# The eigenvalue's last product and quotient in the drain of the graph stage, the scaled matrix at the head of the recurrent stage

**Profiler page.** The page is one execution under the profiler, slowest core; times in us unless marked ns, Lnnn a source line. Parts: engine busy times, 40 slices in busy tenths (PEclk is TensorE's granted clock), DMA queues, the critical chain, the costliest instruction groups (busy, mean ns, idle before and its releaser), DMA issues.

```text
span 881.8 us, 17563 instructions
## 1 busy us (share of the span) xinstructions
PE 788.9 (89%) x6039; PEld 632.6 (72%) x6039; DVE 674.8 (77%) x1536; ACT 605.1 (69%) x1236; POOL 336.4 (38%) x382
## 2 busy tenths in 40 slices
PE   4999969899999889996479999999999999987993
PEld 4999957677788767775346777777777777765662
DVE  6799858977777886667437888888888888883565
ACT  1677749966656455653357888888888888774675
POOL 5378700000000340005232555555555555534666
PEclk9999989999999999998689999999999999996998
DMA  8000000000000000001000000000000000000012
GB/s 321 2 2 1 1 1 1 0 1 1 0 1 1 1 0 1 1 0 55 0 1 2 2 2 1 0 0 0 0 0 0 0 0 0 1 2 1 25 73 96
DMA packets 5959, 13.15 MB, mean 15 GB/s; under 512 B 913, under 2 KB 2194, under 8 KB 5650
## 3 DMA queue, kind: packets, MB, share of 16 engines
q1 hardware_dynamic: 5906, 12.47, 3.9%
HBM read 8.28 MB, written 4.19 MB: 14 GB/s over the span
## 4 chain that ended last, share of the span: by engine, by line
PE 17%; POOL 12%; issue 8%; ACT 7%; DVE 5%; ACTq 1%; POOLq 0%; DVEq 0%
POOL z L1146 4%; ACT z L1257 4%; DVE probT L1413 2%; PE ps L1607 2%; POOL z L1148 2%; PE ps L1569 2%; PE ps L1741 2%; POOL x L1148 2%; POOL rs L1137 2%; PE ps L1562 2%; PE ps L1574 2%; PE ps L1571 2%; PE ps L1620 2%; PE ps L1544 1%; PE ps L1731 1%
## 5 line engine op out<-in xcount | busy, mean ns | idle before, releaser
L752 PE MATMUL ps<-Hhi,WX 128*128 128x512 f32 (+2 forms) x460 | 153.1, 398 | 10.6 <-ACT go_l L796 5.7
L752 PEld LDWEIGHTS ps<-Hhi,WX 128*128 128x128 f32 x460 | 87.4, 190 | 35.7 <-ACT go_l L796 12.2
L1276 ACT ACTIVATE prob<-ps,negmax 128x256 f32<-128x256 f32 x256 | 100.1, 481 | 17.5 <-PE ps L1607 9.1
L796 ACT ACTIVATE l_room<-ps,bias 128x512 f32<-128x512 f32 (+2 forms) x98 | 65.9, 673 | 64.8 <-PE ps L752 62.6
L861 POOL TENSOR_TENSOR Hsum<-Hhi,Hlo 128x512 f32<-128x512 f32 x12 | 18.6, 1574 | 201.5 <-DVE Hlo L849 201.5
L752 PE MATMUL ps<-Hlo,WX 128*128 128x512 f32 (+2 forms) x230 | 90.7, 394 | 0.0
L1413 DVE TENSOR_TENSOR probT<-ps,probT 128x512 f16<-128x512 f32 x128 | 82.2, 682 | 9.4 <-ACT probT L1285 8.1
L1285 ACT ACTIVATE probT<-ps 128x512 f16<-128x512 f32 x128 | 69.7, 601 | 27.6 <-PE ps L1607 27.6
L752 PE MATMUL ps<-hhi_l,WH 128*128 128x512 f32 (+2 forms) x256 | 75.2, 396 | 7.1 <-DVE hhi_l L847 7.1
L1405 DVE TENSOR_REDUCE negmax<-ps 128x4 f32<-128x1024 f32 x64 | 77.8, 1215 | 4.3 <-PE ps L1596 4.0
L1607 PE MATMUL ps<-ident,prob 128*128 128x128 f32 x512 | 69.8, 280 | 1.6 <-DVE probT L1413 1.6
(11 more groups left out here) (208 smaller groups left out, 2122.2 us busy)
## 6 DMA issues: line engine op xcount, KB each, us to landing
X<-in_x SPq DMA_DIRECT2D x8, 512.0 KB, 8.4
out<-res SPq DMA_DIRECT2D x16, 256.0 KB, 2.0
W_raw<-in_Wih SPq DMA_DIRECT2D x1, 1024.0 KB, 12.0
W_raw<-in_Whh SPq DMA_DIRECT2D x1, 1024.0 KB, 12.9
l_room<-in_rows SPq DMA_DIRECT2D x1, 576.0 KB, 3.3
adjT<-in_adjT SPq DMA_DIRECT2D x1, 256.0 KB, 2.8
adj_sb<-in_adj SPq DMA_DIRECT2D x1, 256.0 KB, 4.1
l_room<-in_W SPq DMA_DIRECT2D x2, 128.0 KB, 3.6
```

Source lines behind the costliest of these rows:

```text
L752: return nc.tensor.matmul(ps[:, 4 * L + g, 0:N], W[:, w, p - 1, g * P:(g + 1) * P], v, start=start, stop=stop)
L796: a = nc.scalar.activation(buf[dst[g]][:, L, 0:N], ps[:, 4 * L + g, 0:N], ACT.Tanh if g == G else ACT.Sigmoid, bias=bias[:, 4 * (p - 1) + ...
L1276: last = nc.scalar.activation(prob[:, s % 2, h, :], scores(s)[:, h, :], ACT.Exp, bias=negmax[:, s % 2, h:h + 1])
```

**Timings so far.**

| What | Before |
|---|---|
| time, median of 3 runs (lowest, highest) | 885.59 us (885.43, 886.72) |
| the profiled execution's own time, its span | 883.63 us, 881.8 us |
| busy PE, DVE, ACT, POOL | 788.9, 674.8, 605.1, 336.4 us |
| 401 to 410 us: busy PE, DVE, ACT, POOL; granted PE clock | 7.98, 5.19, 2.28, 3.41 us; 0.81 |
| 410 to 421 us: the same | 6.01, 10.86, 4.74, 10.14 us; 0.76 |
| 421 to 428 us: the same | 0.00, 4.94, 1.73, 2.12 us; 0.50 |
| 120 to 124 us: the same | 2.08, 2.45, 1.51, 0.00 us; 1.00 |
| 124 to 128 us: the same | 0.20, 2.40, 1.06, 0.00 us; 0.69 |

**Reference program.**

```python
h = jnp.maximum(_layernorm(x, axis=-1), 0.0)
x = x + _L0_gnn_ref(h, adj, ...)      # two graph convolutions, then LSTM windows of 1 to 4 steps
h = jnp.maximum(_layernorm(x, axis=-1), 0.0)
x = x + _L1_gnn_ref(h, adj, adj, ...)

# in _L1_gnn_ref:
eig = jnp.linalg.eigvalsh(L)
lam_max = eig[-1] + 1e-08
L_norm = 2.0 * L / lam_max - jnp.eye(N, dtype=L.dtype)
xp = jnp.einsum('mn,bnf->bmf', L_norm, x)
...                                   # layernorm, masked attention, MLP
```

**Change tried.** The product S M is issued by TensorE in the last turn of the graph stage's loop, ahead of the last bound product and of the last unit's second weight product. VectorE takes the first sum (`rayleigh`) ahead of `scale_of_v` and of the last `take_y1`; the second sum, over the squares of M, is the last `sum_squares` of ScalarE, which ran before as well with its result unused, and now goes to `quotient`. The product over partitions follows the last weight product, and VectorE divides (`eigenvalue`) behind the last `take_y1`. The reciprocal `v_scale`, the reciprocal of the eigenvalue and LT are made by VectorE at the head of the recurrent stage. All of this leaves the transposing stage; the second sum over M on VectorE goes away.

```diff
                         dve.wait_ge(v_scaled, 1)
                         nc.vector.tensor_scalar(v_unscale[:], x1_bound_c[:], 1.0 / F16_TOP, LEAST, ALU.mult,
                                                 ALU.max).then_inc(v_scaled, 1)
-                        dve.wait_ge(v_scaled, 2)
-                        nc.vector.reciprocal(v_scale[:], v_unscale[:]).then_inc(v_scaled, 1)
+
+                    def rayleigh():
+                        dve.wait_ge(sq_mm.sem, sq_mm.done(SQUARINGS))
+                        nc.vector.tensor_tensor_reduce(u32[:].rearrange("p a b -> p (a b)"),
+                                                       M[:].rearrange("p a b -> p (a b)"), ps[:, PS_SQ, :], 1.0, 0.0,
+                                                       ALU.mult, ALU.add, quotient[:, 0:1]).then_inc(eig, 1)
+
+                    def eigenvalue():
+                        dve.wait_ge(eig, 9)
+                        nc.vector.reciprocal(lam[:, 0:1], ps[:, PS_TR, 1:2]).then_inc(eig, 1)
+                        dve.wait_ge(eig, 10)
+                        nc.vector.tensor_tensor(lam[:, 1:2], ps[:, PS_TR, 0:1], lam[:, 0:1], ALU.mult).then_inc(eig, 1)
 
                     def trace_of(n):
                         dve.wait_ge(tr_mm.sem, tr_mm.done(n))
...
 
                     for t in range(UNITS + 2):
                         if t == UNITS + 1:
+                            rayleigh()
                             scale_of_v()
                         if t >= 2:
                             take_y1(t - 2)
+                        if t == UNITS + 1:
+                            eigenvalue()
                         if t < UNITS:
                             trace_of(t)
                             if t + 1 < UNITS:
...
 
                     def sum_squares(n):
                         act.wait_ge(tr_mm.sem, tr_mm.done(n - 1))
-                        nc.scalar.activation(sq_junk[:], M[:], ACT.Square, accum_out=squares[:]).then_inc(sum_sq.sem, 1)
+                        total = squares[:] if n < SQUARINGS else quotient[:, 1:2]
+                        nc.scalar.activation(sq_junk[:], M[:], ACT.Square, accum_out=total).then_inc(sum_sq.sem, 1)
 
                     def make_m(n):
                         act.wait_ge(tr_used.sem, tr_used.done(n))
...
                             nc.tensor.matmul(ps[:, PS_ROW, 0:1], x1_bound[:, 0, :], ones[0:1, 0:1], start=True,
                                              stop=True).then_inc(column_mm, 1)
                         if t == UNITS:
+                            pe.wait_ge(m_made.sem, m_made.done(SQUARINGS - 1))
+                            pe_product(pe, S, sq_mm.sem, 1)
                             pe.wait_ge(terms_made, 2)
                             nc.tensor.matmul(ps[:, PS_ROW, P:P + D], ones[:], Wv_bound, start=True,
                                              stop=True).then_inc(bound_mm, 1)
                         if t >= 1:
                             weights1(t - 1)
-                    pe.wait_ge(sum_sq.sem, sum_sq.done(UNITS))
+                    pe.wait_ge(sum_sq.sem, sum_sq.done(SQUARINGS))
+                    pe.wait_ge(eig, 8)
+                    nc.tensor.matmul(ps[:, PS_TR, 0:2], ones[:], quotient[:], start=True, stop=True).then_inc(eig, 1)
 
 
         with ExitStack() as ctx:
...
                     for L in range(LANES):
                         for c in (terms, cell_made, h_made, h_hi, h_lo):
                             c[L].start(dve)
+                    nc.vector.reciprocal(v_scale[:], v_unscale[:])
+                    nc.vector.tensor_scalar(lam[:, 1:2], lam[:, 1:2], 1e-8, 0.5, ALU.add, ALU.mult).then_inc(lt_made, 1)
+                    dve.wait_ge(lt_made, 1)
+                    nc.vector.reciprocal(lam[:, 2:3], lam[:, 1:2]).then_inc(lt_made, 1)
+                    dve.wait_ge(lt_made, 2)
+                    nc.vector.scalar_tensor_tensor(LT[:], adjT[:], lam[:, 2:3], ident2[:], ALU.mult,
+                                                   ALU.subtract).then_inc(lt_made, 1)
+                    dve.wait_ge(lt_made, 3)
 
                     def cell(L, n):
                         t = STEPS[n][3]
...
 
         with ExitStack() as ctx:
             turned = sb("turned", [P, 2, UT, D], F32, ctx)
-            eig_junk = sb("ray_junk", [P, 2, T], F32, ctx)
-            quotient = sb("quotient", [P, 2], F32, ctx)
-            lam = sb("lam", [P, 3], F32, ctx)
-            lt_made = sem("lt_made")
             h_turned = count("h_turned")
             copied = count("copied")
             x_added = count("x_added")
...
                         for k in range(UT):
                             nc.vector.bn_stats(bn[:, unit * UT + k, :], X[:, unit * UT + k, :]).then_inc(bn_made, 1)
 
-                    def quotients():
-                        dve.wait_ge(sq_mm.sem, sq_mm.done(SQUARINGS))
-                        nc.vector.tensor_tensor_reduce(eig_junk[:].rearrange("p a b -> p (a b)"),
-                                                       M[:].rearrange("p a b -> p (a b)"), ps[:, PS_SQ, :], 1.0, 0.0,
-                                                       ALU.mult, ALU.add, quotient[:, 0:1]).then_inc(eig, 1)
-                        dve.wait_ge(eig, 8)
-                        nc.vector.tensor_tensor_reduce(eig_junk[:], M[:], M[:], 1.0, 0.0, ALU.mult, ALU.add,
-                                                       quotient[:, 1:2]).then_inc(eig, 1)
-
-                    def make_lt():
-                        dve.wait_ge(eig, 10)
-                        nc.vector.reciprocal(lam[:, 0:1], ps[:, PS_TR, 1:2]).then_inc(eig, 1)
-                        dve.wait_ge(eig, 11)
-                        nc.vector.tensor_tensor(lam[:, 1:2], ps[:, PS_TR, 0:1], lam[:, 0:1], ALU.mult).then_inc(eig, 1)
-                        dve.wait_ge(eig, 12)
-                        nc.vector.tensor_scalar(lam[:, 1:2], lam[:, 1:2], 1e-8, 0.5, ALU.add, ALU.mult).then_inc(eig, 1)
-                        dve.wait_ge(eig, 13)
-                        nc.vector.reciprocal(lam[:, 2:3], lam[:, 1:2]).then_inc(eig, 1)
-                        dve.wait_ge(eig, 14)
-                        nc.vector.scalar_tensor_tensor(LT[:], adjT[:], lam[:, 2:3], ident2[:], ALU.mult,
-                                                       ALU.subtract).then_inc(lt_made, 1)
-
                     nc.vector.tensor_scalar(maskb[:], adj_sb[:], 0.0, MASKED, ALU.is_le, ALU.mult)
                     nc.vector.tensor_copy(identb[:], ident)
                     for unit in range(UNITS):
...
                             add_x(unit)
                         if unit > 0:
                             moments_x(unit - 1)
-                        if unit == 1:
-                            quotients()
-                        if unit == 4:
-                            make_lt()
                     moments_x(UNITS - 1)
                     dve.wait_ge(bn_made, TILES)
                     layernorm_stats(dve, None, 1)
-                    dve.wait_ge(lt_made, 1)
 
                 @block.scalar
                 def _(act):
...
                                                        h.rearrange("p t o -> p (t o)"), ident)
                         last.then_inc(h_turned.sem, 1)
 
-                    turn(0)
-                    pe.wait_ge(m_made.sem, m_made.done(SQUARINGS - 1))
-                    pe_product(pe, S, sq_mm.sem, 1)
-                    for unit in range(1, UNITS):
+                    for unit in range(UNITS):
                         turn(unit)
-                        if unit == 3:
-                            pe.wait_ge(eig, 9)
-                            nc.tensor.matmul(ps[:, PS_TR, 0:2], ones[:], quotient[:], start=True,
-                                             stop=True).then_inc(eig, 1)
         lstm_ctx.close()
 
 
```

More of the change, by code:

```diff
@@ L132, in build @@
         v_unscale = sb("v_unscale", [P, 1])
+        lam = sb("lam", [P, 3])
+        lt_made = sem("lt_made")
         mo0 = sb("mo0", [P, CHUNKS, 6, CHUNK])
@@ L271, in build @@
             y1 = sb("y1", [P, UB, T], F32, ctx)
+            quotient = sb("quotient", [P, 2], F32, ctx)
             g1be1, x1_bound = (l1_room[0:1, 2 * n * D:2 * (n + 1) * D].rearrange("p (n d) -> p n d", d=D)
```

**After the run.** The edit hardly moved the run time (-0.39%).

| What | Before | After |
|---|---|---|
| median of 22 runs each (lowest, highest) | 885.47 us (880.73, 887.93) | 881.71 us (877.46, 885.10) |
| ratio of the times, 95% interval | | 0.9961 [0.9947, 0.9975] |
| the profiled execution's own time, its span | 883.63, 881.8 us | 877.93, 876.1 us |

The ratio is worth 885.47 x 0.0039 = 3.5 us, between 2.2 and 4.7 us: faster (the medians alone differ by 3.8 us). The two profiled executions differ by more than that, 5.7 us of span, and the profiled execution after is one of the shortest of its 22, so the traces have to be cut into stages before anything is read from them. A and H are split into a high and a low part for the products; `A_lo` and `Hlo` are the low parts, made by VectorE.

A forecast was written before the change was run, and what follows sets the result against it. The transposing stage was taken as bound by GpSimd's twelve adds, with VectorE's moments just behind, both waiting for TensorE's unit 1. 885.6 - 3.7 (transposing stage) + 0.7 (drain) = 882.6 us, 8 in 10 between 881.0 and 884.6 us.

The forecast's parts named there:

- GpSimd's start: Transposing stage: without the product's 3.47 us on TensorE, unit 1 is turned, and GpSimd's adds can start, about 3.0 us sooner.
- VectorE's relief: Transposing stage: VectorE, losing sums, small steps and LT, no longer holds back the add freeing TensorE's bank; about 0.7 us gained.
- The two sums: Transposing stage: part of the work VectorE loses, 0.69 us and as much again, within the 0.7 us gain.
- The drain: End of graph stage: VectorE's first sum, 0.69 us, delays the last take_y1; about 0.7 us lost.
- The product costs nothing there: Drain: product at full clock, 1.89 us, against TensorE's 1.92 us idle waiting for A_lo; costs TensorE next to nothing.
- The reciprocal that left: Drain: the reciprocal that leaves VectorE gives back 0.1 us.
- The division fits: Drain: VectorE's division fits in the time while ScalarE makes the last Hhi.
- The head of the recurrent stage: VectorE idles 5.85 us until the first cell; reciprocals and LT need about 2 us of it, so free.
- The sum: Whole kernel: 885.6 - 3.7 (transposing stage) + 0.7 (drain) = 882.6 us, 0.34% faster.

**Why the prediction was right.**

The forecast was 882.6 us, 0.34% under before, with a range of 881.0 to 884.6 us; measured were 881.71 us and 0.39% (0.25 to 0.53%). The larger part of the mechanism was right; two terms were mis-sized, and one of them was priced on the wrong engine. The main cause of the gain is that the eigenvalue's work left the head of the transposing stage, where TensorE's product kept GpSimd's chain of twelve adds from starting. That stage went from 22.59 to 18.51 us, by 4.08 us, and of these 2.62 us are the product: put back alone, unused, it brings the stage to 21.13 us (and the median of ten runs from 881.02 to 883.57 us, with overlapping times). The other 1.46 us are work that left VectorE.

- **GpSimd's start, forecast 3.0 us sooner:** right in mechanism, a little large. The first add starts 2.66 us instead of 5.25 us behind the first transposes, 2.59 us sooner. The product's record of 3.5 us overlaps at its ends with the transposes of units 0 and 1, so the delay that it makes is shorter than the record.
- **VectorE's relief, forecast 0.7 us:** this term was mis-sized; it is 1.46 us, the difference between the stage before and with the product alone put back. The forecast counted what VectorE's delay of the add of unit 8 costs GpSimd, whose adds paused for 0.85 us because the PSUM bank came free late. The traces show another path: in the kernel before VectorE itself sets the end of the stage, busy for 14.55 of the last 14.73 us. The small operations and LT took 1.97 us there, and about 0.5 us of it VectorE would else have waited for GpSimd. With both sums and LT put back, without the product, GpSimd did not pause at all, and from its first add the stage still took 17.80 instead of 15.85 us. Of the 1.46 us, 0.88 us come back with the product, the small operations and an LT that reads PSUM and so does not wait for GpSimd. The remaining 0.58 us go with LT's wait: LT reads two tensors from SBUF, and beside GpSimd's adds it took 1.29 us, at the head of the recurrent stage 0.75 us. The two sums, which the forecast named too, were worth next to nothing: VectorE idled 1.16 us behind them.
- **The drain, forecast 0.7 us lost:** mis-sized the other way, 0.42 us. The product costs nothing there, as forecast (TensorE's idle time of 1.92 us shrank to 0.18 us). With product, sum and division left out of the drain it was 0.62 us shorter: so much does the first sum of 0.69 us cost on VectorE, since operations on it overlap at their ends in the rows. The reciprocal that left is worth 0.20 us, not 0.1 us. The division fits, as forecast: it ends at 123.93 us, and VectorE then still waits 0.85 us for ScalarE's last Hhi.
- **The head of the recurrent stage, forecast free:** right. The reciprocals and LT run from 127.06 to 128.26 us, 1.2 us and not 2 us, and VectorE then idles 3.45 us more before the first cell, which comes 4.38 us behind the first product, 4.33 us before.
- **The sum:** -4.08 + 0.42 = -3.7 us by the first pair of traces, against -3.5 us [-4.7, -2.2] by the times and -3.0 us forecast. Both mis-sized terms made the forecast gain too small, by 0.8 and 0.3 us, and the 0.4 us by which GpSimd's start was over-sized took a part of that back. That the errors partly cancelled was luck.

The rest of the 5.7 us between the two profiled spans is not the change: 2.2 us were there at the last split of A already, and in a second trace of the changed kernel they were not. What moves the first 120 us by up to 2.9 us between executions (the last split of A starts at 119.6 to 122.5 us over all traces) stays open.

**What to carry to other kernels.**

Work that nobody needs soon is cheap where its engine waits for another one, and dear at the head of a pipeline that fills: 1.89 us of TensorE at full clock in a drain cost nothing, and the same product cost 2.6 us between the first two units of the next stage. Before work is put beside a chain of GpSimd, look whether VectorE's operation reads two SBUF tensors: one operand in PSUM, or another stage, takes it out of GpSimd's way. Before a relief is priced, look which engine works without a wait up to the end of the stage: here it was VectorE, though the pause stood in GpSimd's rows. Where two traces differ by more than the change can explain, cut both into stages from landmark to landmark, and take a second trace of the same kernel before the difference is explained.

**What the hardware showed that was not expected.**

- An operation of VectorE with two SBUF operands can wait for many of GpSimd's, not only for the one under way. LT, 0.75 us alone, took 1.28 to 1.33 us beside the adds in four traces (both of the kernel before, and two with all of VectorE's work put back but not the product), and 6.21 and 6.19 us in the two traces with product and LT back, until GpSimd had finished five adds and run out of work; the transposing stage took 28.3 us. The place of the issue does not tell them apart: LT was issued 5.51 us behind GpSimd's first add in both long cases, and 5.54 and 5.48 us behind it in the kernel before. GpSimd waits in its turn: the add that came behind LT in the kernel before took 1.71 us instead of 1.28 us. Operations that read PSUM and SBUF (0.67 us), or one SBUF tensor (moments, 0.87 us for four tiles), kept their times. The Trainium skill, "SBUF — State Buffer", section "SBUF: two separate sides", says that VectorE with two SBUF inputs and a GpSimd operation that reads SBUF exclude each other for a whole instruction, the later one blocking fully. The traces agree, with 1.67 us for a sum of 0.67 us and 1.37 us for a 128x1 product of 0.16 us; which of the two goes first when an add ends and the next one is ready, the 1.3 us and the 6.2 us do not settle.
- The granted clock returned 2.9 to 6.2 us behind the first product of the recurrent stage, in kernels with the same code up to there, and the first hidden state came 7.9 to 9.3 us behind that product; yet the whole recurrent stage stayed within 271.8 to 273.0 us.
